# The message part's residual sum moves from TensorE to VectorE, and z's products are regrouped

**Profile.** How to read it: one execution, slowest core, us unless ns; L and a number is a source line. 1 busy time by engine, 2 the same in 40 slices (tenths; PEclk the granted TensorE clock), 3 DMA queues, 4 the chain that set the end, 5 groups by cost and what they waited for, 6 DMA issues and landing times. The chain is left out here.

```text
span 6318.5 us, 75199 instructions
## 1 busy us (share of the span) xinstructions
PE 3490.4 (55%) x17463; PEld 2423.7 (38%) x17463; DVE 4195.7 (66%) x16010; ACT 2932.1 (46%) x7129; POOL 3713.9 (59%) x3700
## 2 busy tenths in 40 slices
PE   0525774625430000577777766888699984444443
PEld 0423553625420000344444434656466653343222
DVE  7359996519563697799999987777366654454332
ACT  1945775312200122566667656777466662232110
POOL 0655666656656467653544436666576617676777
PEclk9868998766665555798899988999899995656666
DMA  2224664535412366333544435555244437665333
GB/s 66 77 86 148 200 202 128 172 93 145 116 35 45 93 175 168 105 112 95 111 109 101 108 85 188 187 190 178 86 133 136 133 105 239 190 197 159 121 120 102
DMA packets 512369, 827.34 MB, mean 131 GB/s; under 512 B 108999, under 2 KB 193843, under 8 KB 510796
## 3 DMA queue, kind: packets, MB, share of 16 engines
q1 hardware_dynamic: 396011, 629.55, 30.7%
q0 software_dynamic: 115936, 193.21, 13.6%
HBM read 382.25 MB, written 452.03 MB: 132 GB/s over the span
## 5 line engine op out<-in xcount | busy, mean ns | idle before, releaser
L3038 POOL DMA_INDIRECT gcn_ring<-GT,gcn_index x588 | 587.4, 999 | 199.1 <-issue 170.8
L3139 DVE SCALAR_TENSOR_TENSOR gcn_acc<-gcn_acc,cont,gcn_ring 128x128 f32<-128x128 f32 x588 | 204.5, 348 | 563.9 <-DMA gcn_ring<-GT,gcn_index 562.9
L1575 POOL DMA_INDIRECT light_ring<-C,light_s_u x392 | 383.5, 978 | 327.7 <-DVE light_acc L1618 219.9
L485 POOL DMA_INDIRECT J<-packed,sort_place x392 | 421.8, 1076 | 186.2 <-issue 114.3
L3221 PE MATMUL gcn_psA<-ident,gcn_h 128*128 128x128 f32 x588 | 155.7, 416 | 598.2 <-DVE gcn_h L3142 597.7
L3188 ACT ACTIVATE gcn_hT<-gcn_psA 128x512 f32<-128x512 f32 x147 | 87.8, 597 | 696.8 <-PE gcn_psA L3221 696.4
L3221 PEld LDWEIGHTS gcn_psA<-ident,gcn_h 128*128 128x128 f32 x588 | 100.3, 208 | 636.5 <-DVE gcn_h L3142 636.5
L1418 ACT ACTIVATE tail_h<-tail_x,tail_nmr,tail_std 128x128 f32<-128x128 f32 x784 | 320.7, 483 | 8.6 <-DVE tail_nmr L1349 8.6
L2292 POOL DMA_INDIRECT out<-source_x,source_own_u x196 | 193.7, 988 | 211.9 <-DVE source_x L2378 160.6
L1469 PE MATMUL tail_psT<-ident,tail_h 128*128 128x128 f32 x784 | 144.0, 314 | 266.5 <-ACT tail_h L1418 266.5
L476 POOL DMA_INDIRECT got_s<-TAB,src_u x196 | 207.0, 1056 | 140.3 <-issue 59.5
(11 more groups left out here) (635 smaller groups left out, 13216.4 us busy)
## 6 DMA issues: line engine op xcount, KB each, us to landing
T<-front_t SPq DMA_DIRECT2D x196, 272.0 KB, 2.1
C<-light_acc SPq DMA_DIRECT2D x147, 256.0 KB
source_c<-C SPq DMA_DIRECT2D x147, 256.0 KB
GT<-source_r SPq DMA_DIRECT2D x147, 256.0 KB, 2.3
gcn_own<-GT SPq DMA_DIRECT2D x147, 256.0 KB
RC<-gcn_own SPq DMA_DIRECT2D x147, 256.0 KB
RG<-gat_rows SPq DMA_DIRECT2D x98, 264.0 KB
front_x<-in_x SPq DMA_DIRECT2D x98, 256.0 KB
```

The lines of the kernel that those rows point to most:

```text
L485: nc.gpsimd.indirect_dma_start(out=table, out_offset=bass.IndirectOffsetOnAxis(ap=index[:, c:c + 1], axis=0), in_=rows[:, c, :], in_offset ...
L1575: nc.gpsimd.indirect_dma_start(out=ring[:, n % RING, j, :], out_offset=None, in_=tables[h], in_offset=bass.IndirectOffsetOnAxis(ap=index[: ...
L3038: nc.gpsimd.indirect_dma_start(out=ring[:, n % RING, j, :], out_offset=None, in_=net.GT[i], in_offset=bass.IndirectOffsetOnAxis(ap=index[: ...
L3139: nc.vector.scalar_tensor_tensor(out=acc[:, n % 2, j, :], in0=before, scalar=net.cont[:, c:c + 1], in1=ring[:, n % RING, j, :], op0=ALU.mu ...
```

**Starting point.**

| what | value |
|---|---|
| median of 3 runs | 6319.4 us (6315.4 to 6319.56) |
| the profiled execution's own time | 6320.36 us |
| span of its trace | 6318.5 us |
| TensorE busy | 3490.4 us (55%) |
| VectorE busy | 4195.7 us (66%) |
| ScalarE busy | 2932.1 us (46%) |
| GpSimd busy | 3713.9 us (59%) |
| the message part, from its first to its last instruction | 4521.05 us to 5208.5 us |

**Reference program.**

```
h = jnp.maximum(_layernorm(x), 0.0)                       # h2 in the kernel
src, dst = edge_index
msg_in = jnp.concatenate([h[src], h[dst], edge_attr_64], axis=-1)
messages = jax.nn.relu(msg_in @ Wm1 + bm1) @ Wm2 + bm2    # the part inside relu is z
aggregated = jax.ops.segment_sum(messages, dst, num_segments=n)
upd_in = jnp.concatenate([h, aggregated], axis=-1)
updates = jax.nn.relu(upd_in @ Wu1 + bu1) @ Wu2 + bu2
y = h + updates
x = x + _layernorm(y) * gamma + beta
h = jnp.maximum(_layernorm(x), 0.0)                       # h3, input of the fourth layer
```

**Modification.** Two edits, both in `phase_messages`.

The first: the identity product that adds h2 into the bank of the update is gone. VectorE adds the bank and h2 into a new tile `y` in SBUF (two buffers), waits for its own result, and takes the statistics from y; ScalarE norms y in place of the bank. The bank is free again for the next tile when the sum is made, and h2's buffer likewise; before, the bank was free when ScalarE had normed it.

The second: of z's eight products, the four with hT now stand first and then the four with eT, and the wait for eT stands between the two groups.

```diff
-        yn, x3, h3, h3T = sb("yn", [P, 2, S, D]), sb("x3", [P, RING, S, D]), sb("h3", [P, 2, S, D]), sb("h3T", [P, 2, S, P])
+        y, yn, x3, h3, h3T = sb("y", [P, 2, S, D]), sb("yn", [P, 2, S, D]), sb("x3", [P, RING, S, D]), sb("h3", [P, 2, S, D]), sb("h3T", [P, 2, S, P])
...
+                def new_y(m):
+
+                    W = wide(m)
+                    v.wait_ge(upd_done, m + 1)
+                    freed(v, scaled[1], m, 2)
+                    nc.vector.tensor_tensor(y[:, m % 2, 0:W, :].rearrange(FLAT), ps["upd"][:, 0:W * P], h2[:, m % KEEP, 0:W, :].rearrange(FLAT), ALU.add).then_inc(y_made, 1)
+                    v.wait_ge(y_made, m + 1)
...
-                    statistics(1, n - 4, lambda m, j: ps["upd"][:, j * P:(j + 1) * P], lambda m: v.wait_ge(upd_done, m + 1))
+                    statistics(1, n - 4, lambda m, j: y[:, m % 2, j, :], new_y)
...
-                        freed(act, upd_done, m, KEEP)
+                        freed(act, y_made, m, KEEP)
...
-                        normed(1, m, lambda m, j: yn[:, m % 2, j, :], lambda m, j: ps["upd"][:, j * P:(j + 1) * P], ACT.Identity, yn_made)
+                        normed(1, m, lambda m, j: yn[:, m % 2, j, :], lambda m, j: y[:, m % 2, j, :], ACT.Identity, yn_made)
...
                         pe.wait_ge(hT_made, m + 1)
+                        for j in range(S):
+                            nc.tensor.matmul(ps["z"][:, j * P:(j + 1) * P], hT[:, m % 5, j, :], w["Wm1b"][:, :], start=False, stop=False)
                         pe.wait_ge(eT_made, m + 1)
                         for j in range(S):
-                            out = ps["z"][:, j * P:(j + 1) * P]
-                            nc.tensor.matmul(out, hT[:, m % 5, j, :], w["Wm1b"][:, :], start=False, stop=False)
-                            last = nc.tensor.matmul(out, eT[:, m % 2, j, :], w["Wm1c"][:, :], start=False, stop=j == S - 1)
+                            last = nc.tensor.matmul(ps["z"][:, j * P:(j + 1) * P], eT[:, m % 2, j, :], w["Wm1c"][:, :], start=False, stop=j == S - 1)
...
-                        freed(pe, scaled[1], m, 1)
+                        freed(pe, y_made, m, 1)
                         bias_rows(m, ps["upd"], "bu2")
-                        nc.tensor.matmul(ps["upd"][:, 0:W * P], net.ident[:, :], h2[:, m % KEEP, 0:W, :].rearrange(FLAT), start=False, stop=False)
                         pe.wait_ge(uT_made, m + 1)
```

More of the change, by code:

```diff
@@ L2624, in phase_messages @@
             "xb_made", "gy_made", "h3_made", "h3_turned", "h3T_made", "x0_done", "x0_made", "g0_made"))
-        carried, fetched, count_made, placed = (sem(n_) for n_ in ("carried", "fetched", "count_made", "placed"))
+        carried, fetched, count_made, placed, y_made = (sem(n_) for n_ in ("carried", "fetched", "count_made", "placed", "y_made"))
         FLAT = "p j d -> p (j d)"
```

**Predicted.** It took a cycle of TensorE (h3's turn through z) and ScalarE (z to h3) as the bound. 44 x 1.16 = 51.0 us won, less 1.7 at the end, net 49.3, took the median from 6319.4 to 6270 us, range 6263 to 6278.

**Effect.** The kernel now needs 0.85% less time.

The changed kernel takes 6262.69 us (median of 4 runs, 6259.53 to 6266.42); the kernel before, timed beside it, 6317.4 us (4 runs, 6310.98 to 6319.56). The ratio is 0.9915 [0.9898, 0.9932]: faster, by 54.7 us between the medians where 49.3 was forecast. The forecast was 6270; 6262.7 lies 0.3 under the range that it gave itself (6263 to 6278) and just inside the wider one that takes in its rivals (6262 to 6296).

A forecast was written before the change was run, and what follows sets the result against it.

The forecast's parts named there:

- The bound: A message step's cycle: TensorE alone from h3's turn through z, then ScalarE alone from z to h3, 3.34 us.
- The regrouped z: z's products on TensorE: grouping leaves two emptyings and one open load, 3.23 to 2.07, saving 1.16 us per step.
- Rival 3: z's products on TensorE: no weight load hides in a run, grouping wins nothing, 6321 us; chance 0.04.
- The identity product at nothing: TensorE, beside ScalarE's chain from z to h3: removing its 0.86 us per step only adds idle time, no gain.
- Rival 1: Message steps: TensorE is the bound and both savings, 1.16 and 0.86 us, count, 6231 us; chance 0.03.
- The sum: VectorE's added sum: 0.72 us plus 0.14 for slower yn, at most 0.86, free in a full step with 0.44 slack.
- Rival 2: VectorE's sum: over 0.44 us beyond the 0.86, so yn's end sets r; 6279 to 6292 us; chance 0.08.
- The ends: Message part's ends: no gain for tiles 0 to 4; 0.86 lost for the last two tiles, 1.7 us, bounds 0 and 3.4.
- The sum of terms: Whole message part: 44 steps at 1.16 us won, 51.0, less 1.7 at the end, net 49.3 us.
- The clock: TensorE's granted clock in the message steps: stays at 1.00, the level of 2.4 GHz.
- rival 4: TensorE's clock falls in the longer gaps, 1.66 us lost per step behind h3, 6343 us; chance 0.04.

The follow-up runs named there:

- e1: Kernel before with z's products grouped; identity product kept, no sum on VectorE: 6261.58 us, ratio 0.9926.
- e2: Changed kernel with z's products back in alternating pairs; identity product gone, sum on VectorE kept: 6323.47 us, ratio 1.0006.
- e7: Changed kernel with the turn of h3 made one step later and its eviction moved on ScalarE: 6239.39 us, ratio 0.9871.
- e8: Kernel before with z's products grouped and the turn of h3 one step later; identity product kept, no sum: 6220.67 us, ratio 0.9844.
- e5: Changed kernel with z's products two by two (two hT, two eT, and once more): 6285.82 us, one run.
- e3: Kernel before, z's products still in pairs, but eT and its weight filled with zeros from 64 to 128 rows: 6257.22 us, ratio 0.991.
- e4: Changed kernel with VectorE's sum made three times, each waiting for the one before: 6317.04 us, ratio 1.0002.

**Why the prediction was right.**

**The bound.** It was right: two pieces, TensorE from the turn of h3 through z and ScalarE from z to h3. e1 and e2 show it: 1.16 off z is 1.16 off the step, 0.86 off the work in the second piece is none. e7 and e8 show it from the other side: with the turn out of the cycle both kernels leave 11.88.

**The regrouped z.** 2.07 forecast, 2.07 measured; the period 11.88, and 11.88 measured ((5105.64 - 4594.95)/43, between z of tiles 5 and 48). The price of a change between 64 and 128 rows, 0.09 and 0.11 from the earlier trace rows, held in e5 and went to nothing in e3. Loads hide in runs of 64 rows as of 128 (1.09 and 0.98 for eight passes), and the open ones stand where the rows change. The Trainium skill (TensorE: Matmul & The Clock Gate, Part 3, The mechanism) has a load overlap only where row groups differ. Within these runs they do not differ, so the measurement decides against that rule here. The Trainium skill (TensorEngine Tiling (Array Packing), Key Properties) says that a change of the tiling mode drains TensorE. The 0.09 gap at each change agrees with that, if a change of rows is such a change of mode, which no run here shows. Rival 3 falls.

**The identity product at nothing.** This was right. The gaps are 0.46 and 0.85, forecast 0.6 and 0.8. Rival 1 falls: after and e1 have the same step.

**The sum.** In a full step it is free, as forecast, but its size was off: 0.86 was counted and 0.61 taken (e1), so r keeps 0.69 and not 0.44, and the root 0.87 and not 0.62. The sum is 0.69 with its semaphore (4816.03 to 4816.72), not 0.72. And it fills room that VectorE had anyway: in e1 the reciprocal waits for ScalarE's root and begins 0.53 behind the aggregate (4808.51 to 4809.04), in the changed kernel 0.30 behind it (4817.62 to 4817.92). So 0.23 of the 0.69 is covered, which leaves 0.46; with the 0.15 of the slower yn (1.65 for 1.50) that makes the 0.61. Of the 0.69, 0.17 is ScalarE's own wait, so the sum may grow by some 0.5 (e4). Rival 2 names the right mechanism, as e4 and e7 show; here it stayed below its threshold.

**The ends.** For the end 1.7 were counted. From z of tile 48 to the next part it takes 61.38 (5105.64 to 5167.02) after 61.39 before (5158.45 to 5219.84). Its own z is 1.16 shorter, so 1.15 were lost, within the bounds. That is partly luck: e2 lost 5.5 there, beyond the bound of 3.4, when the clock fell. Up to z of tile 5 the part is 0.44 shorter (76.81 to 76.37), where no gain was counted. This is two uncounted terms that nearly cancel: in e1 it is 2.1 shorter, and the sum takes 1.65 of that back, so even there the sum is not free.

**The sum of terms.** 43 x 1.16 + 0.4 = 50.3 in the part, forecast 49.3. The span shrank by 58.9: 2.5 of it lie ahead of the part and 6.1 behind it, where nothing was changed. Both lie within the scatter of the kernel before, whose 23 runs beside e1 to e4 go from 6300.18 to 6327.11. So of the 54.7 between the medians about 50 are the change, and the rest is not shown to be; that the time came out at the low end of the range is mostly this rest, not the mechanism.

**The clock.** It was 1.00 from 4600 to 5100 us, as forecast; rival 4 did not come in the full steps. But its mechanism is nearer than the earlier trace rows let one think. It came in steps of e4 and at the end of e2's part, and in the changed kernel's first steps the clock fell once too (0.83 from 4570 to 4580 us, 1.00 there in the kernel before).

**What to carry to other kernels.**

Products of one accumulation whose contraction rows differ (here 64 and 128) are worth grouping by rows, or filling up with zeros to the same rows: each change costs 0.2 us here, about as much as an f32 product of 128 columns (0.22). Before work is moved from the busiest engine, look for the cycle that sets the step: busy for 12.32 of 13.04, TensorE still hid a product of 0.86 that was worth nothing, and the operation that replaces it must be weighed against the slack on the engine to which it goes. When a cycle is named, break it: moving one turn by a step took another 0.92 off the step that grouping had left (11.88 in e1, 10.96 in e8), nearly as much as the 1.16 of the change.

**What was not expected of the hardware.**

Products over 64 rows cost more than the same with 64 rows of zeros added, when they stand between products over 128 rows: z 3.23 against 1.78 (e3). And the clock fell in some steps whose pauses were 1.37 and 0.85 (e4, granted 0.95 to 0.97 per 100 us), and behind pauses of 1.82 and 0.70 (end of e2). It stayed in most of e4's steps with the same pauses, behind 1.83 and 0.85 (end of the changed kernel's part), behind the single one of 1.60, and with the 0.46 and 0.85 of the changed kernel's steps. What tells these cases apart no run here shows.
